# Where the causal mask of the row maxima is added: by matmuls into PSUM, or by VectorE inside the maximum

## The diff under test

In B units the four mask matmuls per pair of heads on the maxima's side are gone. A tile `causal` of 128 x 512 bf16, 384 columns of zeros and the 128 x 128 mask, is built once. VectorE's `tensor_reduce` is replaced, for B units, by `tensor_tensor_reduce`: it computes (scores + causal) times -1, writes this back over the scores in PSUM, and reduces it by the minimum, starting from 1e30, into the same column of `negmax`. A and C units, and the exponents' side with its own mask matmuls, stay as they are.

```diff
--- before.py
+++ after.py
@@ -372,8 +372,9 @@
         ident = consts[:, 0:P]
         expert_no = consts[:, 4 * P:4 * P + TT * E]
         token_no = consts[:, 4 * P + TT * E:]
-        halves = sb("halves", [P, 5, P], BF16)
-        unit_a, unit_b, mask_q, mask_k, tri = (halves[:, j, :] for j in range(5))
+        halves = sb("halves", [P, 4, P], BF16)
+        causal = sb("causal", [P, T], BF16)
+        unit_a, unit_b, mask_k, tri = (halves[:, j, :] for j in range(4))
         ones_bf = sb("ones_bf", [P, P], BF16)
         ident_h = sb("ident_h", [P, P], F16)
         negmax = sb("negmax", [P, 2, S_UNITS // NG], F32)
@@ -701,7 +702,7 @@
             for b in stretches(pe, blocks):
                 np_ = 1 - b.parity
                 if b.n == -1:
-                    pe.wait_ge(cst_set, 15)
+                    pe.wait_ge(cst_set, 14)
                     pe.wait_ge(s["rope_in"], b.at("rope_in"))
                 if b.n == 0:
                     pe.wait_ge(s["rope_in"], b.at("rope_in"))
@@ -748,20 +749,8 @@
                         for hh in range(2):
                             rows = slice(PART * hh, PART * hh + STACK)
                             mm = nc.tensor.matmul(psS[:, banks[hh], 0:n], stack_of(par, 0)[rows, hp, qt * P:(qt + 1) * P],
-                                                  stack_of(par, 1)[rows, hp, 0:n], start=True, stop=kind != "B",
-                                                  skip_group_check=kind == "B")
-                            if kind != "B":
-                                mm.then_inc(s["scores_q"], 1)
-                        if kind == "B":
-                            for hh in range(2):
-                                rows = slice(PART * hh, PART * (hh + 1))
-                                nc.tensor.matmul(psS[:, banks[hh], n - P:n], unit_a[rows, :], mask_q[rows, :], start=False,
-                                                 stop=False, skip_group_check=True)
-                            for hh in range(2):
-                                rows = slice(PART * hh, PART * (hh + 1))
-                                mm = nc.tensor.matmul(psS[:, banks[hh], n - PART:n], unit_b[rows, :], mask_q[rows, 0:PART],
-                                                      start=False, stop=True, skip_group_check=True)
-                                mm.then_inc(s["scores_q"], 1)
+                                                  stack_of(par, 1)[rows, hp, 0:n], start=True, stop=True)
+                            mm.then_inc(s["scores_q"], 1)
 
 
                     def exponents():
@@ -1169,8 +1158,12 @@
 
                             need(dve, s["negmax_rows"], b.at("negmax_rows", t // 8 if b.kind else 0))
                         dve.wait_ge(s["scores_q"], b.at("scores_q", k + 1))
-                        nc.vector.tensor_reduce(negmax[:, g % 2, at:at + 1], psS[:, S_BANKS[u // 2][j], 0:n], AX_X, ALU.max,
-                                                negate=True).then_inc(s["max_done"], 1)
+                        scores, to = psS[:, S_BANKS[u // 2][j], 0:n], negmax[:, g % 2, at:at + 1]
+                        if kind == "B":
+                            nc.vector.tensor_tensor_reduce(scores, scores, causal[:, T - n:T], -1.0, -NEG, ALU.add, ALU.min, to
+                                                           ).then_inc(s["max_done"], 1)
+                        else:
+                            nc.vector.tensor_reduce(to, scores, AX_X, ALU.max, negate=True).then_inc(s["max_done"], 1)
                     if t == b.recip_slot and b.prev:
 
                         dve.wait_ge(s["packed_0"], b.at("packed_0"))
@@ -1215,17 +1208,15 @@
 
 
                         lo, hi = slice(0, PART), slice(PART, P)
-                        neg = consts[:, P:2 * P]
                         nc.vector.tensor_copy(unit_a[lo, :], ident[lo, :]).then_inc(cst_set, 1)
                         nc.vector.tensor_copy(unit_b[lo, lo], ident[lo, hi]).then_inc(cst_set, 1)
                         nc.vector.tensor_copy(unit_b[lo, hi], ident[lo, lo]).then_inc(cst_set, 1)
-                        nc.vector.tensor_copy(mask_q[lo, :], neg[lo, :]).then_inc(cst_set, 1)
+                        nc.vector.tensor_copy(causal[:, T - P:T], consts[:, P:2 * P]).then_inc(cst_set, 1)
                         nc.vector.tensor_copy(mask_k[lo, hi], consts[lo, 2 * P:2 * P + PART]).then_inc(cst_set, 1)
                         nc.vector.tensor_copy(unit_a[hi, lo], ident[hi, hi]).then_inc(cst_set, 1)
                         nc.vector.tensor_copy(unit_a[hi, hi], ident[hi, lo]).then_inc(cst_set, 1)
                         nc.vector.tensor_copy(unit_b[hi, :], ident[hi, :]).then_inc(cst_set, 1)
-                        nc.vector.tensor_copy(mask_q[hi, lo], neg[hi, hi]).then_inc(cst_set, 1)
-                        nc.vector.memset(mask_q[hi, hi], NEG).then_inc(cst_set, 1)
+                        nc.vector.memset(causal[:, 0:T - P], 0.0).then_inc(cst_set, 1)
                         nc.vector.tensor_copy(mask_k[hi, hi], consts[hi, 2 * P + PART:3 * P]).then_inc(cst_set, 1)
                         nc.vector.memset(mask_k[:, lo], NEG).then_inc(cst_set, 1)
                         nc.vector.memset(ones_bf[:, :], 1.0).then_inc(cst_set, 1)
```

## The computation

```python
att = jnp.einsum('bhqd,bhkd->bhqk', q, k) * scale          # 8 sequences, 16 heads, 512 x 512
causal = jnp.tril(jnp.ones((T, T), bool))
att = jnp.where(causal[None, None], att, -jnp.inf)
y = jnp.einsum('bhqk,bhkd->bhqd', jax.nn.softmax(att, axis=-1), v)
```

## Where the time went without the edit

| what | before |
|---|---|
| median of 3 runs | 1722.81 us (1716.28 to 1732.44) |
| profiled execution | 1722.99 us, span 1721.2 us |
| mean granted TensorE clock | 0.939 |
| PE busy | 1464.6 us (85%) |
| PE weight loads busy | 656.5 us (38%) |
| DVE busy | 1216.5 us (71%) |
| ACT busy | 1065.1 us (62%) |
| POOL busy | 651.2 us (38%) |
| chain that ended last | PE 51%, DVE 19%, DMA 8%, issue 6%, POOL 6%, ACT 6% |
| of it, maxima's scores (psS, L750) | 8% |
| of it, maxima on VectorE (L1172) | 9% |

### Profiler output for the unedited kernel

One profiled execution on the slowest core, in us unless ns is written; L12 is line 12 of the kernel. 1 busy time (PEld: TensorE's weight loads), 2 busy tenths in 40 slices (PEclk: granted clock), 3 DMA queues, 4 the chain that ended last, 5 costly groups with the idle time before them and its releaser, 6 DMA issues.

```text
span 1721.2 us, 37861 instructions
## 1 busy us (share of the span) xinstructions
PE 1464.6 (85%) x14610; PEld 656.5 (38%) x14610; DVE 1216.5 (71%) x2438; ACT 1065.1 (62%) x2135; POOL 651.2 (38%) x535
## 2 busy tenths in 40 slices
PE   3389999999998898978978989879879778679997
PEld 1122332332233433323334334333333232249997
DVE  6488788887776775865857857767758668347775
ACT  2258778787777586655656746756656557515553
POOL 2525664466322423134234324332351311124554
PEclk8589999999999999998989979999989989789999
DMA  5424544343332343323323412332333221137771
GB/s 158 114 59 130 145 115 117 105 124 102 86 77 79 98 116 74 97 74 76 86 70 82 104 48 76 102 82 64 82 85 84 62 62 37 36 136 257 266 257 64
DMA packets 119479, 175.82 MB, mean 102 GB/s; under 512 B 26273, under 2 KB 85895, under 8 KB 114696
## 3 DMA queue, kind: packets, MB, share of 16 engines
q1 hardware_dynamic: 111376, 158.50, 32.7%
q0 software_dynamic: 5888, 14.24, 2.5%
q10 hardware_dynamic: 2048, 0.83, 0.2%
HBM read 102.33 MB, written 51.18 MB: 89 GB/s over the span
## 4 chain that ended last, share of the span: by engine, by line
PE 51%; DVE 19%; DMA 8%; issue 6%; POOL 6%; ACT 6%; SPq 2%; another core or an unknown queue 2%; POOLq 0%; DVEq 0%; ACTq 0%
PE psO L727 12%; DVE negmax L1172 9%; PE psM L463 9%; PE psS L750 8%; PE psK L463 6%; PE psK L781 5%; DMA recipB<-recip_scratch 4%; PE psS L463 4%; ACT probs L1010 4%; PE psK L680 2%; DMA shared<-shared 2%; DVE xn L1144 1%; PE psM L817 1%; POOL recipB L1454 1%
## 5 line engine op out<-in xcount | busy, mean ns | idle before, releaser
L1172 DVE TENSOR_REDUCE negmax<-psS 128x1 f32<-128x512 f32 (+3 forms) x1536 | 869.4, 615 | 317.3 <-PE psS L762 147.8
L1010 ACT ACTIVATE probs<-psK 128x512 f32<-128x512 f32 (+3 forms) x1536 | 754.0, 544 | 352.4 <-PE psK L781 181.5
L727 PE MATMUL psO<-probs,V 128*32 128x256 f32 (+1 forms) x5632 | 450.8, 393 | 24.1 <-ACT U L1002 14.5
L750 PE MATMUL psS<-stack 48*128 48x512 f16 (+3 forms) x1536 | 285.7, 368 | 98.5 <-DVE negmax L1172 86.0
L781 PE MATMUL psK<-stack 50*128 50x512 f16 (+3 forms) x1536 | 282.0, 363 | 38.7 <-DMA stack<-mrows 17.9
L750 PEld LDWEIGHTS psS<-stack 48*128 48x128 f16 x1536 | 74.4, 93 | 418.6 <-DVE negmax L1172 326.8
L727 PEld LDWEIGHTS psO<-probs,V 128*32 128x32 f32 x5632 | 114.0, 109 | 210.5 <-issue 116.3
L781 PEld LDWEIGHTS psK<-stack 50*128 50x128 f16 x1536 | 76.8, 96 | 72.1 <-ACT probs L1010 28.1
L1408 POOL TENSOR_TENSOR rstd<-lnt,minus_half 128x4 f32<-128x4 f32 x24 | 24.7, 1028 | 201.6 <-DVE lnt L1136 201.6
L1534 POOL DMA_INDIRECT out_dram<-stack,put_to x32 | 76.8, 2399 | 17.8 <-issue 9.1
L463 PE MATMUL psM<-xT,wx 128*128 128x512 f16 x288 | 74.5, 387 | 4.8 <-DVE mrows L1277 2.5
(11 more groups left out here) (192 smaller groups left out, 2089.9 us busy)
## 6 DMA issues: line engine op xcount, KB each, us to landing
spare<-in_L_ffn_w_dram SPq DMA_DIRECT2D x32, 1024.0 KB, 5.8
parts_scratch<-parts SPq DMA_DIRECT2D x192, 128.0 KB
stack<-parts_scratch SPq DMA_DIRECT2D x96, 256.0 KB, 4.0
stack<-parts_scratch SPq DMA_DIRECT2D x96, 128.0 KB, 3.8
packed<-U SPq DMA_DIRECT2D x192, 64.0 KB
recipB<-recip_scratch SPq DMA_DIRECT2D x48, 256.0 KB
shared<-shared SPq DMA_DIRECT2D x48, 128.0 KB, 2.0
probs<-back_scratch POOLq DMA_DIRECT2D x16, 258.0 KB, 3.2
```

The lines of the kernel that those rows point to most:

```text
L727: mm = nc.tensor.matmul(psO[32 * i:32 * i + 32, q0:q1], v_of(par)[:, kt, 2 * g + i % 2 + PAIRS * (i // 2), :], probs[:, (unit + i % 2) % P ...
L750: mm = nc.tensor.matmul(psS[:, banks[hh], 0:n], stack_of(par, 0)[rows, hp, qt * P:(qt + 1) * P], stack_of(par, 1)[rows, hp, 0:n], start=Tr ...
L1010: nc.scalar.activation(probs[:, t % P_RING, i, q0:T], psK[:, S_BANKS[t][i], q0:T], ACT.Exp, scale=SM_SCALE / (1 if b.kind == "A" else WSCA ...
L1172: nc.vector.tensor_reduce(negmax[:, g % 2, at:at + 1], psS[:, S_BANKS[u // 2][j], 0:n], AX_X, ALU.max, negate=True).then_inc(s["max_done"], 1)
```

## A guess before measuring

TensorE's program order was taken to set the pace in the 256 causal slots, with steps over to VectorE. From 1723 us, minus 15 us for removed matmuls, plus 5 us for the new operation, gave 1713 us, range 1695 to 1741 us.

## On the chip

The kernel now needs 0.74% more time.

The changed kernel takes 1734.11 us in the median of 36 runs (1722.12 to 1749.57), the kernel before 1722.82 us (1710.33 to 1738.88) in 36 runs beside it. The ratio is 1.0074, with a 95% interval from 1.0054 to 1.0094: slower by about 11 to 13 us.

A forecast was written before the change was run, and what follows sets the result against it.

The forecast's parts named there:

- the sum: Whole kernel: 1723 us before, minus 15 us for the removed mask matmuls, plus 5 us for the new operation, 1713 us.
- Four mask matmuls cost TensorE 0.09 us a slot, 23 us at most, 15 us likely: Causal slots, TensorE: removing them saves 0.09 us in each of 256, 23 us at most; two thirds taken, 15 us.
- The new operation adds about 40 ns, a quarter of it on the path, 5 us: VectorE, causal maxima: an estimated 40 ns for each of 512 operations, 20 us, a quarter on the path, 5 us added.
- Some slots run at half clock and give twice: Among the 256 causal slots: those at half clock would save twice the 0.09 us of TensorE time.
- The way to the other side: Causal maxima on VectorE: new operation 150 ns dearer than plain reduction, 77 us, half on the path; 1746 us, slower.

## Afterwards

### Why the prediction was wrong

The prediction was 1713 us, a gain of 10 us, in a range from 1695 to 1741; it came out at 1734 against 1723, inside the range and on the wrong side. The main cause of the loss is TensorE's clock. That the change could move the clock was a step that the sum did not have at all. The mask matmuls were small, but they were also activity in a stretch where TensorE has little. The program goes through bodies of 32 slots, each one attention of one sequence. In the cross-attention bodies the causal maxima of the next body run ahead in slots 20 to 31, and slots 20 and 21 already hold idle gaps of 1.4 us each. With the mask matmuls the granted clock fell to about half (1.2 GHz) in slots 21 to 23 of one of six such bodies; without them it falls in four of six. These three slots then take 11.8 us and not 7.7, and in the profiled executions they take 11.7 us more over the six bodies, of 16.8 us in the whole kernel. The runs that show it: with the mask matmuls left out only in slots 20 to 31 of the bodies in front of a causal one, and VectorE untouched, the kernel took 1.0068 of the time before (1.0034 to 1.0103) at a clock of 0.926 against 0.939; with all of them left out, and VectorE untouched, the clock was 0.923 in the median run against 0.937, and five of the six bodies fell; with the new VectorE operation alone, and the matmuls kept, the clock was 0.937 in the median run, as before; and two dummy matmuls in each of slots 20 and 21 brought the changed kernel from 1.0074 to 0.998 (0.9923 to 1.0036) of the time before. The same dummies in the kernel before gave 0.9969 (0.99 to 1.0038), so a part of that gain may not belong to the change.

The idle gap in slot 21 did not grow; only the work around it shrank. TensorE's transposes in slot 21 of one of these bodies, in the timeline before (idle time in brackets):

```profile
872.28 0.66 PE L817 MATMUL psM<-consts,xn 128*128 128x128 f32 x4 [1.41 <-DVE mrows L1277]
```

and after, where they already run at half clock behind the same 1.41 us:

```profile
872.08 1.12 PE L806 MATMUL psM<-consts,xn 128*128 128x128 f32 x4 [1.41 <-DVE mrows L1268]
```

The Trainium skill says in "TensorE: Matmul & The Clock Gate", section "What's actually happening", that a monitor sets the clock by how busy the engine has been recently. The trace agrees in this case, as the clock falls where work is taken from between equal gaps.

Point by point:

- *Four mask matmuls cost TensorE 0.09 us a slot, 23 us at most, 15 us likely.* The 0.09 us was right as TensorE's own step: in one slot the exponents' scores start 0.31 us behind the maxima's before and 0.22 us after. But the slots did not shorten by it. The clean measure is a stretch at full clock in these kernels, slots 9 to 14 of a causal body. In windows of that stretch (length first), before:

```profile
913.99:921.56 7.57, 7.52 (x121) 3.85 (x121) 5.36 (x14) 5.59 (x15) 5.98 (x6) 1.00 0.76 169
```

  with the mask matmuls left out and a plain reduction:

```profile
912.11:919.42 7.31, 7.20 (x97) 3.28 (x98) 5.31 (x14) 5.60 (x17) 6.89 (x6) 1.00 0.70 182
```

  and after the change:

```profile
917.04:924.46 7.42, 7.17 (x97) 3.29 (x98) 6.00 (x26) 5.59 (x17) 6.67 (x6) 1.00 0.69 178
```

  The removal gives 0.26 us in six slots, 0.043 us a slot or, as an estimate, 11 us in 256, where 0.09 us had been taken for TensorE-bound slots and 15 us for the sum. TensorE's busy time falls by 0.32 us in the six slots, not by 6 x 0.09 = 0.54 us, and its idle time grows from 0.05 to 0.11 us.
- *The new operation adds about 40 ns, a quarter of it on the path, 5 us.* Its pass took 33 ns more at 512 columns, and with the accumulator read VectorE was busy for 58 ns more an operation (1246.3 against 1216.5 us in all). The stretch above is 0.11 us longer with it than without, 0.018 us a slot or, as an estimate, 5 us in 256. The 5 us were right in that stretch, though by other factors than 40 ns and a quarter; the run with the operation alone (1.0048, 0.9977 to 1.0119) is too wide to confirm it for the whole kernel.
- *The sum is what remains.* At full clock 0.15 us in six slots does remain, an estimated 6 us in 256 slots. It did not arrive, and 11 to 13 us were lost instead, so 17 to 19 us went elsewhere: to the falls of the clock, and perhaps to the places named below. "Some slots run at half clock and give twice" was the wrong use of the clock: I took it as given and multiplied by it, where the change moved it. The trace of the kernel before had 6.25 us of TensorE work in the 7.73 us of slots 21 to 23, and one body of six at half clock there before anything was changed.
- *The way to the other side was a dear new operation, 1746 us.* It is slower, but not for that reason: the price was 58 ns of VectorE's time, not 150 ns. And its 1746 us lay above the stated range.

Two more places hold differences. In slots 15 to 18 of the same six bodies, windows give 49.53 us before and 59.53 us after. That is 10 us more, nearly as much as in slots 21 to 23; the rest of the kernel gave some of it back, as the whole differs by 16.8 us.

```profile
sum 49.53, PE 40.93 PEld 11.75 DVE 47.87 ACT 35.16 POOL 34.71; mean PE 6.82 PEld 1.96 DVE 7.98 ACT 5.86 POOL 5.79
```

```profile
sum 59.53, PE 47.84 PEld 11.78 DVE 52.07 ACT 35.96 POOL 39.05; mean PE 7.97 PEld 1.96 DVE 8.68 ACT 5.99 POOL 6.51
```

One of the six is below full clock there before (0.85), four after (0.71 to 0.84), so part of this is again the clock. No mask matmul on the maxima's side stood in these four slots. Yet in all five profiled executions of kernels that leave out some or all of them the six stretches took 54.5 to 65.7 us together, and in the three that keep them 49.5 to 53.2 us. The other part is a wait: TensorE waits for VectorE's maxima behind the small layer-norm operations, and some of these take longer while GpSimd works. The first of them takes 0.17 us in the median of 24. In the timeline before, it starts late in GpSimd's product and takes 0.68 us; both end at 858.6:

```profile
856.22 2.37 POOL L1454 TENSOR_TENSOR shared<-packed,recipB 128x1024 f32<-128x1024 f32 x1 [5.17 <-DMA recipB<-recip_scratch]
...
857.93 0.68 DVE L1126 TENSOR_TENSOR lnt<-stats 128x4 f32<-128x4 f32 x1
...
861.45 0.39 PE L750 MATMUL psS<-stack 48*128 48x512 f16 x2 [1.67 <-DVE negmax L1172]
```

After, it starts early in the same product and takes 1.43 us; both end at 857.5, and TensorE's wait is longer:

```profile
855.11 2.35 POOL L1445 TENSOR_TENSOR shared<-packed,recipB 128x1024 f32<-128x1024 f32 x1 [5.93 <-DMA recipB<-recip_scratch]
...
856.05 1.43 DVE L1115 TENSOR_TENSOR lnt<-stats 128x4 f32<-128x4 f32 x1
...
860.21 0.39 PE L751 MATMUL psS<-stack 48*128 48x512 f16 x2 [2.31 <-DVE negmax L1166]
```

And slots 28 and 29 became shorter while slots 30 and 31 became longer, where the longest waits of ScalarE and VectorE are put down to a remote releaser. The two balance: 31.04 + 35.71 = 66.75 us before, 20.04 + 46.15 = 66.19 us after, for the six bodies:

```profile
sum 20.04, PE 16.77 PEld 4.25 DVE 10.94 ACT 13.78 POOL 16.30; mean PE 2.80 PEld 0.71 DVE 1.82 ACT 2.30 POOL 2.72
...
sum 46.15, PE 19.59 PEld 7.98 DVE 16.90 ACT 13.24 POOL 27.29; mean PE 3.27 PEld 1.33 DVE 2.82 ACT 2.21 POOL 4.55
```

A saving ahead of a wait that ends by its own time would only be moved into that wait. Both places are read from profiled executions alone, one for each kernel, and no run tested them, so they are argued and not shown; they may be why leaving out the mask matmuls early, in the causal bodies alone, gave no gain (1.0028, 0.9998 to 1.0059). That stays open, and so does the exact share of the new operation in the whole.

### What to carry to other kernels

Before work is taken from TensorE, look at the granted clock in the stretches where that work stands. Here a stretch with idle gaps, in which one body of six already fell to the lower level, fell in four of six when a few small matmuls went, and a fall cost 4 us where the matmuls removed from these three slots had cost 0.2 us of TensorE's time. A sum of durations at full clock is valid only if the clock stays; add a term for it, or test with dummy matmuls in the gap, and put them into the kernel before as well. And when matmuls go and the busy time of TensorE does not fall, compare the mean clock before anything else.

### What the runs showed of the hardware

- The fall of the clock went with very little: the gap of 1.41 us in slot 21 was the same, and 12 matmuls of 0.19 to 0.22 us each in three slots (61 matmuls against 73, and 0.22 us less of busy time), with those of the slots beside them, made the difference between one body of six below full clock and four or five of six.
- The VectorE operation that adds, negates and reduces in one pass from PSUM and SBUF back to PSUM took 714 ns for 512 columns, 33 ns more than the plain reduction. Its accumulator read of 141 ns can overlap the next operation (in one slot both begin at 657.28), and VectorE's busy time rose by 58 ns for each such operation.
- A VectorE operation on 128x4 elements that takes 0.17 us in the median took 0.68 and 1.43 us where it ran during a GpSimd product of 128x1024 elements, and ended together with it.
